# A twelve-layer block on one core: the order of the first loads, the place of the rotation tables, the expert gate, a softplus in factors, and products of constants in more places

### What is the reference?

```python
# L0_attn, state space: ...
y = y * silu(z);  return y.reshape(B, T, H * P) @ Wout.T
# L0_xattn and L3_xattn, axial rotation of q and k (freqs: 2 per position coordinate)
ang = pos[..., :, None] * freqs
cos, sin = jnp.cos(ang), jnp.sin(ang)
# L0_ffn, low-rank experts: E = 8, R = 16, K = 2
gates = softmax(x @ Wr + br + bonus)
topk_vals, topk_idx = top_k(gates, K)
w = (one_hot(topk_idx, E) * (topk_vals / topk_vals.sum())[..., None]).sum(axis=-2)
h = relu(einsum('btd,edr->betr', x, Wd) + bd)
out = einsum('bte,betd->btd', w, einsum('betr,erd->betd', h, Wu) + bu)
# L1_attn, selective scan: 16 states
dt = softplus(dt_x @ W_dt.T + b_dt)
dA = exp(einsum('bld,dn->bldn', dt, A));  dBx = dt * Bm * x
h = dA_t * h + dBx_t;  y_t = einsum('bdn,bn->bd', h, C_t)
```

### What was edited?

The constants are loaded first, then X in two halves, then the small weights of the first sublayer; its Wout follows behind the first z weights. The transposes of X are in the loading block and start on each half's landing. The rotation tables are made inside the last block of the state space: the angles go through a bank that its second step will use, VectorE does one operation on them in each of steps 4 to 9, and ScalarE takes the sine and cosine after the last step's copy. In the low-rank experts the comparisons are done for all batches at once, the gates are spread to 32 columns for each batch so that two transposes turn them, and the bias products come from row groups of 32 for two pairs of batches at a time. In the scan the polynomial is multiplied out as four quadratics and a linear factor, of which ScalarE makes the squares and the linear term and VectorE the products, in two halves. `hold_clock` is called in the experts, in the two-part attention, in every attention epilogue (3 products between the turns of O and the first products), at an attention's last read (4), and with 5 in place of 7 at its start. `bu` is laid out in four row groups. The block `rope_tables` and the block `transpose_x` are gone.

```diff
 def load_inputs(p, x, const):
+
     nc, s = p.nc, p.s
+    x_loaded = (s.loaded, s.rest_loaded)
+    late = sum(p.layouts[SUBLAYERS[0]][0]["wo"])
     with nc.Block(no_gpsimd_drain=True) as block:
         @block.sync
         def _(sync):
-            for dst, src in ((p.X[:, :, :], x), (p.const[:, :], const)):
-                sync.dma_start(dst, src).then_inc(s.loaded.up(16), 16)
-            n = p.layouts[SUBLAYERS[p.sub]][1]
-            if n:
-                sync.dma_start(p.arena[p.sub % 2][:, :n], p.dram[SUBLAYERS[p.sub]]).then_inc(s.loaded.up(16), 16)
-            sync.wait_ge(s.loaded.sem, s.loaded.at(s.loaded.here - 1))
+            sync.dma_start(p.const[:, :], const).then_inc(s.const_loaded.up(16), 16)
+            for half in range(2):
+                four = slice(4 * half, 4 * half + 4)
+                sync.dma_start(p.X[:, four, :], x[:, four, :]).then_inc(x_loaded[half].up(16), 16)
+            n = p.layouts[SUBLAYERS[0]][1]
+            sync.dma_start(p.arena[0][:, late:n], p.dram[SUBLAYERS[0]][:, late:n]).then_inc(s.first_loaded.up(16), 16)
+            p.first_total = s.first_loaded.at(15)
 
         @block.vector
...
-            dve.wait_ge(s.loaded.sem, s.loaded.at(s.loaded.here - 1))
+            dve.wait_ge(s.const_loaded.sem, s.const_loaded.at(15))
             nc.vector.tensor_copy(p.c16("ident"), p.c("ident"))
...
-    p.close()
-
-
-def transpose_x(p):
-
-    nc, s = p.nc, p.s
-    with nc.Block(no_gpsimd_drain=True) as block:
+
         @block.tensor
         def _(pe):
+            pe.wait_ge(s.const_loaded.sem, s.const_loaded.at(15))
             for b in range(B):
+                if b % 4 == 0:
+                    pe.wait_ge(x_loaded[b // 4].sem, x_loaded[b // 4].at(15))
                 for c in range(DC):
                     ins = nc.tensor.transpose(p.bank[b // 2][:, (b % 2 * DC + c) * P:(b % 2 * DC + c + 1) * P],
                                               p.X[:, b, c * P:(c + 1) * P], p.c("ident"))
...
@@ -485,6 +490,7 @@
             if O is not None:
                 turn_O(0)
                 turn_O(1)
+                hold_clock(p, bank[3], 3)
             for j in range(J + 2):
                 if j < J and added is not None:
                     products(j)
...
@@ -812,7 +818,7 @@
                 if r % 2 == 0:
                     hold_clock(p, bank[7], (6, 0, 4)[r])
                 score(0, r)
-            hold_clock(p, bank[7], 7)
+            hold_clock(p, bank[7], 5)
             pe.wait_ge(s.loaded.sem, s.loaded.at(15))
             for u in range(U + 2):
                 more, here = u + 1 < U, u < U
@@ -836,6 +842,8 @@
                     turn_read(u - 2)
                 if 1 <= u <= U:
                     read(u - 1)
+                if u == U:
+                    hold_clock(p, bank[2], 4)
 
         @block.scalar
...
@@ -1116,6 +1074,8 @@
                 def _(pe):
                     pe.wait_ge(s.sums_ready.sem, s.sums_ready.at(0))
                     nc.tensor.matmul(bank[0][:, 0:3], p.c("ones"), ternary.sums[:, :], start=True, stop=True).then_inc(s.spread_ready.up(), 1)
+                    pe.wait_ge(s.deviation_ready.sem, s.deviation_ready.at(0))
+                    hold_clock(p, bank[1], 8)
                     for n in range(8):
                         k, j = divmod(n, B // 2)
                         pe.wait_ge(s.x_ready.sem, s.x_ready.at(k))
...
@@ -1808,7 +1768,11 @@
                     for g in range(4):
                         landed = s.loaded if g == 0 else s.weights0
                         sync.dma_start(z_raw[g].rearrange("p (c n) -> p c n", c=DC), p.dram["ssm_z"][g]).then_inc(landed.up(16), 16)
+                    n = PAIRS * D
+                    sync.dma_start(p.arena[0][:, :n], p.dram[SUBLAYERS[0]][:, :n]).then_inc(s.wo_loaded.up(16), 16)
                     p.load_next(sync)
+
+                wo_total = s.wo_loaded.at(15)
 
                 @block.gpsimd
                 def _(pool):
...
+                    pe.wait_ge(s.first_loaded.sem, p.first_total)
...
+                    act.wait_ge(s.first_loaded.sem, p.first_total)
...
+                    dve.wait_ge(s.first_loaded.sem, p.first_total)
...
+        position = sb("position", [2, T])
+        turns = sb("turns", [P, T])
+        angle = sb("angle", [P, T])
         with nc.Block(no_gpsimd_drain=True) as block:
+
+            @block.sync
+            def _(sync):
+                sync.dma_start(position[:, :], p.dram["pos"]).then_inc(s.loaded.up(16), 16)
+                sync.wait_ge(s.gated_ready.sem, s.gated_ready.at(-1))
+                sync.dma_start(p.ctxT[:, :], p.dram["ctxT"]).then_inc(s.const_loaded.up(16), 16)
+                sync.wait_ge(s.const_loaded.sem, s.const_loaded.at(15))
 
...
+                pool.wait_ge(s.wo_loaded.sem, wo_total)
...
+                def turning(n):
+                    if n == 4:
+                        then(nc.vector.tensor_scalar(turns[:, :], angle[:, :], float(1 / (2 * np.pi)), 12582912.0, ALU.mult, ALU.add))
+                    if n == 5:
+                        then(nc.vector.tensor_scalar(turns[:, :], turns[:, :], -12582912.0, None, ALU.add))
+                    if n == 6:
+                        then(nc.vector.scalar_tensor_tensor(angle[:, :], turns[:, :], -6.28125, angle[:, :], ALU.mult, ALU.add))
+                    if n == 7:
+                        then(nc.vector.scalar_tensor_tensor(angle[:, :], turns[:, :], float(6.28125 - 2 * np.pi), angle[:, :], ALU.mult, ALU.add))
+                    if n == 8:
+                        then(nc.vector.tensor_scalar(angle[:, :], angle[:, :], -3.1415925, 3.1415925, ALU.max, ALU.min))
+                    if n == 9:
+                        nc.vector.scalar_tensor_tensor(turns[:, :], angle[:, :], -1.0, angle[:, :], ALU.mult, ALU.max
+                                                       ).then_inc(s.angle_ready.up(), 1)
+
                 dve.wait_ge(s.gated_ready.sem, s.gated_ready.at(-1))
                 scale(0)
+                dve.wait_ge(s.tile_ready.sem, s.tile_ready.at(0))
+                then(nc.vector.tensor_copy(angle[:, :], turned(1)))
                 scale(1)
                 for n in range(PAIRS):
...
                         scale(n + 2)
+                    turning(n)
...
                 turn(0)
+                pe.wait_ge(s.loaded.sem, s.loaded.at(15))
+                for half in range(2):
+                    ins = nc.tensor.matmul(turned(1)[:, half * 512:(half + 1) * 512], p.c("angle")[0:2, :], position[:, half * 512:(half + 1) * 512],
+                                           start=True, stop=True)
+                ins.then_inc(s.tile_ready.up(), 1)
...
@@ -2297,6 +2298,9 @@
                     if n >= 2:
                         act.wait_ge(s.pv_done.sem, s.pv_done.at(n - 2))
                     nc.scalar.copy(scaledT[0][:, n % 2, :, :].rearrange("p b t -> p (b t)"), turned(n)).then_inc(s.oT_ready.up(), 1)
+                act.wait_ge(s.angle_ready.sem, s.angle_ready.at(0))
+                nc.scalar.activation(p.sin[:, :], angle[:, :], ACT.Sin)
+                nc.scalar.activation(p.cos[:, :], turns[:, :], ACT.Sin, bias=p.tiny[:, 2:3], scale=-1.0)
...
         hT = sb("hT_experts", [P, B, P])
-        gatesT = sb("gatesT", [E, T])
+        spaced = sb("gates_spaced", [P, 2, B // 2, 32])
+        gatesT = sb("gatesT", [P, 2, P])
         wr, wd = p.wc("wr", DC), p.wc("wd", DC)
...
         with nc.Block(no_gpsimd_drain=True) as block:
+            @block.gpsimd
+            def _(pool):
+                nc.gpsimd.memset(spaced[:, :, :, :], 0.0).then_inc(s.operands_ready.up(), 1)
+
             @block.sync
             def _(sync):
                 p.load_next(sync)
...
+                for half in range(2):
+                    ins = nc.tensor.transpose(bank[3][:, half * P:(half + 1) * P], spaced[:, half, :, :].rearrange("p j e -> p (j e)"),
+                                              p.c("ident"))
                 ins.then_inc(s.hT_psum.up(), 1)
+                hold_clock(p, bank[7], 6)
                 pe.wait_ge(s.h_ready.sem, s.h_ready.at(0))
                 for b in range(B):
                     ins = nc.tensor.transpose(bank[5 + b // 4][:, b % 4 * P:(b % 4 + 1) * P], h[:, b, :], p.c("ident"))
                 ins.then_inc(s.hT_psum.up(), 1)
+                hold_clock(p, bank[7], 5)
 
             @block.scalar
             def _(act):
                 act.wait_ge(s.dt_ready.sem, s.dt_ready.at(0))
                 nc.scalar.activation(gates[:, :, :], logits[:, :, :], ACT.Exp).then_inc(s.exp_ready.up(), 1)
                 act.wait_ge(s.hT_psum.sem, s.hT_psum.at(0))
-                nc.scalar.copy(gatesT[:, :], p.psum[:E, 3 * 512:5 * 512])
+                nc.scalar.copy(gatesT[:, :, :].rearrange("p h t -> p (h t)"), bank[3][:, :2 * P])
                 act.wait_ge(s.hT_psum.sem, s.hT_psum.at(1))
                 nc.scalar.copy(hT[:, :, :].rearrange("p b t -> p (b t)"), p.psum[:, 5 * 512:7 * 512])
 
...
```

(126 more changed lines are left out.)

14 lines of the change are left out of this document (3 added, 11 removed).

### What did one profiled run look like?

How to read it: one execution, slowest core, us unless ns; L and a number is a source line. 1 busy time by engine, 2 the same in 40 slices (tenths; PEclk the granted TensorE clock), 3 DMA queues, 4 the chain that set the end, 5 groups by cost and what they waited for, 6 DMA issues and landing times. The chain is left out here.

```text
span 1970.8 us, 32008 instructions
## 1 busy us (share of the span) xinstructions
PE 1597.4 (81%) x11585; PEld 1179.0 (60%) x11625; DVE 1436.8 (73%) x2398; ACT 777.2 (39%) x1231; POOL 522.2 (26%) x588
## 2 busy tenths in 40 slices
PE   4899999999887987266758668889996998888853
PEld 4678888887873663022346434578774885645631
DVE  3199999998556854899678584557675896658698
ACT  2366666676232542233324321333343001425532
POOL 1333333342322411377303102310000331415200
PEclk8999999999898987588878769999998999999975
DMA  3000000000000000000000002000000220010000
GB/s 145 22 28 27 27 27 27 27 27 6 1 12 13 2 8 35 0 0 0 26 23 2 28 1 110 1 26 11 11 21 23 90 75 32 4 57 2 2 1 21
DMA packets 17855, 49.22 MB, mean 25 GB/s; under 512 B 2003, under 2 KB 8276, under 8 KB 16470
## 3 DMA queue, kind: packets, MB, share of 16 engines
q1 hardware_dynamic: 17750, 47.78, 7.2%
HBM read 46.73 MB, written 1.05 MB: 24 GB/s over the span
## 5 line engine op out<-in xcount | busy, mean ns | idle before, releaser
L2157 DVE SCALAR_TENSOR_TENSOR arena<-psum,arena 128x1016 f32<-128x1016 f32 (+2 forms) x240 | 303.4, 1264 | 36.0 <-ACT arena L2094 30.3
L894 DVE TENSOR_REDUCE limits<-psum 128x4 f32<-128x512 f32 (+2 forms) x256 | 148.0, 619 | 77.8 <-PE psum L751 46.1
L2003 PE MATMUL psum<-ssm_XT_hi,ssm_split 128*128 128x512 f32 x640 | 195.0, 407 | 11.5 <-POOL ssm_split L1962 5.7
L862 ACT ACTIVATE PT<-psum 128x1024 f32<-128x1024 f32 x112 | 108.6, 1022 | 107.8 <-PE psum L782 107.8
L2003 PEld LDWEIGHTS psum<-ssm_XT_hi,ssm_split 128*128 128x128 f32 x640 | 116.3, 192 | 36.9 <-POOL ssm_split L1962 10.7
L2094 ACT ACTIVATE arena<-psum,arena 128x1024 f32<-128x1024 f32 x80 | 89.2, 1115 | 106.4 <-PE psum L2003 105.0
L2522 PE MATMUL psum<-expert,x 128*128 128x256 f16 x1024 | 113.9, 275 | 16.6 <-POOL expert L2508 16.6
L2660 POOL TENSOR_TENSOR fed<-dtx,b_all 128x1024 f32<-128x1024 f32 x32 | 103.2, 3244 | 77.6 <-ACT b_all L2709 44.1
L751 PE MATMUL psum<-K,QR 32*128 32x256 f32 (+1 forms) x320 | 112.3, 421 | 9.0 <-DVE limits L894 6.4
L2522 PEld LDWEIGHTS psum<-expert,x 128*128 128x128 f16 x1024 | 101.1, 99 | 29.2 <-issue 16.7
L2535 DVE SCALAR_TENSOR_TENSOR acc<-psum,gate_now,acc 128x256 f32<-128x256 f32 x256 | 111.1, 482 | 8.3 <-PE psum L2522 7.6
(11 more groups left out here) (437 smaller groups left out, 3823.0 us busy)
## 6 DMA issues: line engine op xcount, KB each, us to landing
expert_mask<-in_expert_masks SPq DMA_DIRECT2D x32, 256.0 KB, 2.6
arena<-in_ssm_in SPq DMA_DIRECT2D x16, 384.0 KB, 2.9
arena<-in_L_xattn SPq DMA_DIRECT2D x1, 5120.0 KB, 14.9
arena<-in_ssm_in SPq DMA_DIRECT2D x16, 256.0 KB, 3.0
arena<-in_L_ffn SPq DMA_DIRECT2D x1, 2592.0 KB, 10.2
arena<-in_L_xattn SPq DMA_DIRECT2D x2, 1280.0 KB, 8.0
arena<-in_L_attn SPq DMA_DIRECT2D x1, 2272.0 KB
arena<-in_L_ffn SPq DMA_DIRECT2D x1, 2176.0 KB, 8.8
```

What stands on the lines that cost most here:

```text
L862: nc.scalar.activation(PT[:, u % 2, 2 * k:2 * k + 2, :, :].rearrange("p r h q -> p (r h q)"), p.psum[:, (2 + 2 * k) * 512:(4 + 2 * k) * 51 ...
L894: ins = nc.vector.tensor_reduce(limits[:, u % 2, r, :, k], score_bank(r)[:, :].rearrange("p (h k) -> p h k", h=4)[:, :, lo:hi], AX.X, ALU. ...
L2003: ins = nc.tensor.matmul(bank[tile_bank(r, tile) + half][:, :], w_part(tile, kw, c), x_part(kx, c, slice(half * 512, (half + 1) * 512)), s ...
L2157: ins = nc.vector.scalar_tensor_tensor(out[:, :, ago:], product[:, :, :P - ago], tap, out[:, :, ago:], ALU.mult, ALU.add)
```

### How long did it take before?

| | before |
|---|---|
| time, median of 3 runs | 1976.24 us (1974.83 to 1978.85) |
| the profiled execution: time, span | 1972.57 us, 1970.8 us |
| busy: PE, DVE, ACT, POOL | 1597.4 (81%), 1436.8 (73%), 777.2 (39%), 522.2 us (26%) |
| granted TensorE clock, 740 to 766 us (epilogue of the low-rank experts) | 0.61 of full speed |
| granted TensorE clock, 705 to 726 us (epilogue of the first rotated attention) | 0.90 of full speed |
| ScalarE, one pass of 128 x 1024 out of PSUM (L862) | 1022 ns mean |

### Did it help?

New time over old: 0.9773, so faster.

The changed kernel takes 1931.66 us (median of 4, 1930.17 to 1934.06) against 1976.74 us (median of 4, 1974.83 to 1978.85): a ratio of 0.9773, 95% interval 0.9756 to 0.979, or 45.1 us less. Run once more on another occasion it took 1930.59 us at a ratio of 0.9783 (0.9742 to 0.9824); one execution of the kernel before took 4244.34 us there, more than twice the others, and no ratio uses it. The profiled execution took 1934.06 us, the longest of its four, with a span of 1932.3 us; before, it was 1972.57 and 1970.8 us, 4 us under the median.

A forecast was written before the change was run, and what follows sets the result against it. Four stages where TensorE waits, all on the path between barriers, were taken to act. Gains of 9 + 10 + 7 + 12.5 + 1 = 39.5 us gave 1937 us, range 1928 to 1949.

The forecast's parts named there:

- First loads: Kernel start: with constants and X first, the state space begins at about 17 in place of 26.24; 9 us go.
- Rotation tables: Tables' block, 13.5 us, goes whole; about 3 us precede the last state-space block's first step, give or take 0.5; net 10.
- Experts: Low-rank experts' epilogue: constant products keep the clock near full, VectorE then bounds it; 7 us go with merged comparisons.
- Softplus: Scan's softplus: VectorE's 34 us become fourteen operations, 17.4 us, plus about 4 us of waits for ScalarE; net 12.5 us.
- Products of constants in the attentions: Attention epilogues: holds cost 0.7 us each and give back about a microsecond in three; called 1 us gained.
- The rival, longer steps that miss their turn: State space's sixteen steps miss turns, attentions' clock falls: 3 us a step or 48 against 39.5, about 1985 us; slower: 0.02.

### Why was the prediction right, point by point?

The main cause of the 45.1 us: four stages, each shut off from the next by a block's end, became shorter, and nearly all of that reached the end of the span. In three of them TensorE waited, as forecast; in the fourth, the epilogue of the low-rank experts, it did not wait but multiplied at half clock. By the beginning of the scan's loop the changed kernel is 41.7 us ahead in one profile and 42.0 in the other. The softplus gives 12.4 of it, the rotation tables 9.6, the low-rank experts 8.7, the first loads 8.6, and 2.3 come from the z products behind the loads, which ran at full clock. The prediction was 1937 us with 39.5 us gained, and 1928 to 1949; the time was 1931.66.

**First loads, forecast 9 us: 8.6.** Before, everything waited for the landing of the arena, whose late weights are used nearly 500 us on. With the loads of before put back alone the state space opened at 26.17 us in place of 17.68. The 2.3 us behind it were in no term of the forecast: the z products ran at half clock (0.57) in both profiles with the old loads, but also in two of the seven with the new ones.

**Rotation tables, forecast 13.5 less 3 and 0.5, net 10: 9.6.** The block's 13.5 us went whole. The price in the state space's last block, put at 3 us for what precedes the first step and 0.5 for the rest, was 4.25 us, all of it before the third turn: the angles' products took 2.0 us, TensorE waited 1.0 us longer for the scaling behind the copy of the angles, and, which the forecast did not have, the next turn and products ran at a clock of 0.50 to 0.77, 1.5 us longer. The six operations on the angles cost nothing, as forecast, though not because they fit VectorE's idle 1.39 us in a step: three of them took 1.76 us and the idle time went to zero. The steps kept their pitch of 3.74 us, since the latest split still ended 0.47 us before TensorE came to the products that need it. The clock took 1.5 us in the epilogue behind (at 0.53 from 570 to 577 us, where before it ran at full clock) and gave 1.8 back in the projections, which before had started at 0.52 after the 10 us of waiting for the tables. With the block put back alone the first rotated result came 9.6 us later.

**Experts, forecast 7 us, with the clock as the reason: 8.7.** The forecast was that products of constants in the waits keep the clock near full and that VectorE then bounds the epilogue. It read the 1.22 us of one product as that of a pair; the sum did not depend on it. In the changed kernel the epilogue takes 14.5 us in place of 22.9, and in it TensorE waits for VectorE. The clock is most of this: with the products of constants in place but the experts' products in the order of before, the epilogue took 15.6 us at a granted clock of 0.98, where before it took 22.9 at 0.54. The new order, which the forecast did not price, gave the last 1.15 us: a hidden product over 128 rows and a bias product over 32 that alternate cost 1.22 us a pair at full clock, and 0.77 when four of each run behind one another. The Trainium skill, "TensorEngine Tiling (Array Packing)", section "Key Properties", says that a change of tiling mode drains TensorE and that different tiles can load and multiply in parallel; the two figures agree with that, though no run here parts the one from the other. What keeps the clock up is only in part shown: without the products of constants, in the new order, it was 0.70 and not 0.54, and the sublayer lost 2.5 us of the 8.7, VectorE's first wait growing from 5.70 to 8.17 us. The merged comparisons and the two transposes, to which the forecast also pointed, were worth at most 0.3 us: the sublayer up to the epilogue took 18.8 us for 19.1, with the clock at half in its first products in both.

**Softplus, forecast 12.5 us: 12.4.** The count of VectorE's operations of 1.23 us and some 4 us of waits for ScalarE (1.04, 2.04 and 1.43 us in the trace) was right, because both engines' prices stood in the rows of before. With the softplus of before put back alone the loop began 12.5 us later, and the loop itself took the same 138.4 us with and without it.

**Products of constants in the attentions, forecast 1 us: not shown.** The forecast gave 0.7 us for three of them and about a microsecond back in three attentions, sizes for which it named no row. With those of before put back alone, the first attention was up to 2.2 us ahead, its first scores at a clock of 0.91 and not 0.72: with five products before them these scores have 6.8 to 10.2 us at half clock in every profile, with the seven of before 3.4. Up to the last sublayer that kernel was 0.9 us behind, of which 0.6 stood before the first attention; its two-part attention lost 4.7 us, but four kernels that keep the new products lost 2.6 to 2.9 there as well. No run parts the single holds.

**The rival, longer steps that miss their turn, at 1985 us:** it did not happen. The splits did come late in the steps with the added operations, by up to 0.76 us behind ScalarE's copy, but within what TensorE's own work in a step left them.

**What the sum leaves over.** The four stages gave 39.3 us where 38.5 were forecast; that the medians show 45.1 and not 39.5 is in part luck. 41.7 us at the scan's loop became 38.5 at the end of one profiled execution and 42.1 at the end of the other; the 45.1 of the medians are the 38.5, the 4.2 by which the profiled execution of before was under its median, and the 2.4 by which that of the changed kernel was over it. Behind the loop nothing but the attentions' holds was changed. There the place of the half-clock stretches differs from execution to execution: the same program gains 3 us from 1095 to 1272 us in one profile over the other, and in the last sublayer 149 untouched matmuls took 32.0 us at a granted clock of 0.95 or 37.1 at 0.67. The Trainium skill, "TensorE: Matmul & The Clock Gate", "Part 1: The HAM clock gate", says that "the default state is throttled, and activity releases the throttle", and that the moment of the switch varies from run to run; the two profiles of the changed kernel agree with the second. A part put back alone cost 16 to 19 us in the medians where its own stage shows 8.5 to 12.5, and the kernel with the experts' order of before 12 us where its sublayer shows 1.2; the last sublayer holds 3 to 5 us of it in three profiles, and the rest has no cause that is shown. Whether a given edit makes such a loss likelier, or only these executions had it, stays open.

### What carries over to other kernels?

Where stages are shut off from each other by a barrier, read the gain of a change from the same landmark in the two traces, stage by stage, and not from the difference of two medians: here one untouched sublayer alone moved by up to 5 us. A chain on one engine can be shortened, here from 34 us to 21, by giving the other factors of a product to an idle engine, and its new length can be summed from the durations that both engines already show. Before a stage is called a wait of TensorE, its busy time and its granted clock are worth reading together: the experts' epilogue was busy for 20.6 of 22.9 us at 0.54. Products that only hold the clock paid here where the next engine waited for the products behind them; in the attentions these runs cannot tell what they are worth.

### What did the runs show of the hardware that was not expected?

The Abs, Exp, Square, Identity and Relu passes of 128 x 1024 fp32 on ScalarE cost 1.06 to 1.14 us in the mean, a little less than a VectorE product of the same size (1.23), and the trace has no table load among them. In the last block of the state space three of VectorE's operations on the angles, each a scalar_tensor_tensor with both tensors in SBUF, took 1.76 us, and GpSimd's products in the same steps up to 1.82; the three others, with one tensor, took 1.23, as the scalar_tensor_tensor operations of the softplus did, and with the tables in their own block GpSimd's products took 0.73 to 1.09. None of them was on the path. A hidden product over 128 rows and a bias product over 32 cost 1.22 us a pair when they alternate and 0.77 in runs of four.
